# Two transformer layers on one core: the zero fill of the expert rows in one place, and an output projection one block later

## The edit

The condition on the fills changes: turn 2 issues all four, and turns 0 and 1 none. In the first layer, where a dense block is at work (`c` from 0 to 6), `out_b(c + 1)` comes after `up(c, 2)` and no longer before it.

```diff
@@ TensorE, first layer, for c in TURNS: for i in range(HT0):
-                    if i == 2 and isB(c + 1):
+                    if i == 2 and isB(c + 1) and not isF(c):
                         out_b(c + 1)
...
                     if isF(c):
                         up(c, i)
+                        if i == 2 and isB(c + 1):
+                            out_b(c + 1)
                         if i >= 2:
                             down(c, i - 2)
@@ ScalarE, second layer, end of turn(c, ...)
-                if isinstance(c, int) and c < 3:
-                    clear(c)
-                    if c == 2:
-                        clear(3)
+                if isinstance(c, int) and c == 2:
+                    for i in range(4):
+                        clear(i)
```

## The computation

```python
x = x + ga * _L0_attn_ref(h, ...)      # layer 0: linear attention with memory, x is 4 x 1024 x 256
h = _layernorm(x) * (1 + cb) + sb
x = x + gb * _L0_ffn_ref(h, ...)       # two experts by top-1, plus a shared dense block of 1024 hidden units
h = _layernorm(x) * (1 + ca) + sa      # layer 1, with its own modulation
x = x + ga * _L1_attn_ref(h, ...)      # windowed attention over channels
h = _layernorm(x) * (1 + cb) + sb
x = x + gb * _L1_ffn_ref(h, ...)       # 16 experts, top-2, with a capacity:
    expert_inputs = zeros((E, C, d)).at[idx_flat, pos_c].add(x_pair)
    expert_outputs = vmap(_mlp)(expert_inputs, w_gate, w_up, w_down)
```

## Where the time went without the edit

| what | before |
|---|---|
| device time, median of 3 (lowest to highest) | 1313.01 us (1310.95 to 1315.63) |
| the profiled execution: its own time, and its span | 1310.51 us, 1308.8 us |
| TensorE busy, VectorE busy, ScalarE busy | 1126.3 us (86%), 793.3 us (61%), 632.8 us (48%) |
| issues of the four fills on ScalarE's queue, start | 621.82, 651.31, 686.92 and 687.50 us |
| first-layer projection at 158.20 us: TensorE idle before it, until | 1.04 us, ScalarE's copy of the combined heads |
| `b_exp`, once in each turn of the second layer's attention: first to last start | 617.4 to 823.6 us, 8 times |

### Profiler output for the unedited kernel

How to read it: one execution, slowest core, us unless ns; L and a number is a source line. 1 busy time by engine, 2 the same in 40 slices (tenths; PEclk the granted TensorE clock), 3 DMA queues, 4 the chain that set the end, 5 groups by cost and what they waited for, 6 DMA issues and landing times. The chain is left out here.

```text
span 1308.8 us, 21988 instructions
## 1 busy us (share of the span) xinstructions
PE 1126.3 (86%) x7590; PEld 1027.0 (78%) x7590; DVE 793.3 (61%) x1749; ACT 632.8 (48%) x1203; POOL 501.7 (38%) x382
## 2 busy tenths in 40 slices
PE   3889999999999999636678888748997999999995
PEld 3668888889899999625566777636886999999995
DVE  2478777776344343266677888656554666666662
ACT  3456666644566666422534334323443555555552
POOL 1321112212000000166652323212765488888886
PEclk9879999999999999858888888659997999999998
DMA  8111110000667766320999400043554567777753
GB/s 277 33 33 49 39 43 17 13 28 23 201 215 237 232 215 207 134 86 29 128 116 132 63 16 17 33 140 106 186 187 146 139 153 168 171 175 158 171 94 41
DMA packets 143299, 152.13 MB, mean 116 GB/s; under 512 B 13631, under 2 KB 134175, under 8 KB 143219
## 3 DMA queue, kind: packets, MB, share of 16 engines
q1 hardware_dynamic: 99458, 105.80, 25.4%
q0 software_dynamic: 21600, 34.04, 12.4%
q10 hardware_dynamic: 22160, 11.25, 7.8%
HBM read 68.45 MB, written 46.81 MB: 88 GB/s over the span
## 5 line engine op out<-in xcount | busy, mean ns | idle before, releaser
L2332 POOL DMA_INDIRECT out<-expert_out,ew_idx x80 | 141.3, 1766 | 34.6 <-issue 20.4
L244 PE MATMUL Y<-f_hS,sw 128*128 128x256 f32 (+1 forms) x400 | 133.7, 334 | 0.4 <-DMA sw<-rw 0.4
L949 DVE TENSOR_TENSOR f_parts<-f_hid,f_parts 128x256 fp32r<-128x256 f32 x136 | 57.8, 425 | 118.5 <-ACT f_parts L677 118.5
L245 PE MATMUL Y<-f_hS,sw 128*128 128x256 f32 (+1 forms) x400 | 127.2, 318 | 0.0
L246 PE MATMUL Y<-f_hS,sw 128*128 128x256 f32 (+1 forms) x400 | 126.7, 317 | 0.0
L244 PE MATMUL X<-expert_hin,ew_h 128*128 128x320 f32 (+1 forms) x384 | 120.1, 313 | 2.4 <-DVE expert_hin L1935 1.7
L245 PE MATMUL X<-expert_hin,ew_h 128*128 128x320 f32 (+1 forms) x384 | 119.1, 310 | 0.0
L246 PE MATMUL X<-expert_hin,ew_l 128*128 128x320 f32 (+1 forms) x384 | 118.9, 310 | 0.0
L2341 POOL DMA_INDIRECT ew_gains<-batch_gates,ew_batch x80 | 88.9, 1111 | 42.0 <-issue 22.6
L674 ACT ACTIVATE f_hid<-Y,b1of 128x256 f32<-128x256 f32 x136 | 64.5, 474 | 65.2 <-PE Y L246 25.8
L481 POOL DMA_INDIRECT ffn_rows<-b_h,slots x32 | 33.5, 1047 | 152.7 <-DVE slots L819 145.4
(11 more groups left out here) (406 smaller groups left out, 3590.1 us busy)
## 6 DMA issues: line engine op xcount, KB each, us to landing
sw<-rw SPq DMA_DIRECT2D x68, 512.0 KB, 5.0
expert_rows<-zeros ACTq DMA_DIRECT2D x4, 2580.0 KB, 26.6
ew_rows<-expert_rows SPq DMA_DIRECT2D x16, 645.0 KB, 4.5
ew_raw<-in_L_ffn_w_gate SPq DMA_DIRECT2D x16, 352.0 KB
ew_raw<-in_L_ffn_w_up SPq DMA_DIRECT2D x16, 352.0 KB
a_xn<-ffn_rows SPq DMA_DIRECT2D x17, 256.0 KB, 4.6
ffn_out<-f_gated SPq DMA_DIRECT2D x17, 256.0 KB, 4.4
staging<-in_L_ffn_w SPq DMA_DIRECT2D x8, 512.0 KB, 3.7
```

Of the source, the lines that this page charges most:

```text
L244: pe.matmul(out, wh, xh, start=start, stop=False)
L245: pe.matmul(out, wh, xl, start=False, stop=False)
L949: v.tensor_tensor(hidl2[:, n % 6], hid2[:, n % 4], hidh2[:, n % 6].bitcast(F32), ALU.subtract).then_inc(pv_lo, 1)
L2332: pool.indirect_dma_start(dram["out"], bass.IndirectOffsetOnAxis(idx[:, un.q, j:j + 1], 0), sw.out[:, un.q, j, :], None, compute_op=ALU.ad ...
```

## Measured

Slower: a run takes 2.8% more time than it did.

The changed kernel takes 1348.99 us (median of 4 runs, 1346.82 to 1351.96) where the kernel before takes 1312.16 us (4 runs): slower, ratio 1.0278, 95% interval 1.0249 to 1.0306, about 37 us. The profiled execution has a span of 1350.2 us, for 1308.8 before.

What follows compares the result with a forecast made beforehand. It took TensorE to bound the first layer and a chain through TensorE, VectorE and ScalarE the second layer's attention. 1313 + 44 (hold) - 4 (projection) + 1 (clock) = 1354 us, range 1333 to 1368.

Steps and rivals of the forecast that it cites:

- The hold for two further fills: ScalarE's queue, end of turn 2: third and fourth fill each wait for room, freeing ScalarE about 48 or 30 us later.
- the first branch: ScalarE's queue drains at the pace of landing, some 24 us a fill, so ScalarE comes free about 48 us later.
- That nearly all of it reaches the end: Second layer's attention: the next turn needs ScalarE's split and copies, so nearly all the delay reaches the end; taken as 44 us.
- its two branches: ScalarE free about 48 us later at the pace of landing, or about 30 us later at 15 us a fill.
- That turns 0 and 1 get back little by losing their fills: Second layer's first two turns: little gain, as each fill was issued beside other work and no wait named them.
- The projection behind the third dense block: First layer: TensorE gets a dense block while ScalarE copies the combined heads; about 4 us returned over seven turns.
- A microsecond for TensorE's clock after the pause: After ScalarE's pause in the second layer: 1 us added for TensorE's clock.

## Afterwards

### Why the prediction was right, and where its terms were off

**The main cause.** The change made the kernel 37 us slower because four fills in a row, issued by ScalarE, hold ScalarE's own queue while earlier fills drain. In the changed kernel the second to fourth issue took 54.5 us, ScalarE stood idle for 51.58 us with nothing but the issue to wait for, and the turn with the pause, from one exponential to the next, took 67.59 us where it had taken 28.56. With three fills in a row this turn took 49.82 us and the kernel 1334.9 us; with the same four on SyncE's idle queue the turn took 27.83 us and the kernel 1307.6 us, below the 1313.9 of before beside it. The bytes moved are not the cause: with only the projection moved, the turn behind this one took 28.41 us while two fills drained under it, and 28.40 us without fill traffic, when SyncE had issued the fills earlier.

**The hold for two further fills.** The prediction took it from the one long issue of before (14.94 us for the second of two) that the third and fourth would each wait for room. At the pace of landing, some 24 us, ScalarE would come free 48 us later than before; at 15 us each, 30 us later. The wait was right and the pace of the first branch too long: the two issues took 21.3 and 19.8 us, and counted from turn 2's exponential ScalarE came free 39.7 us later than before (59.33 us for 19.66). The 26.6 us to land that stood behind the pace, given for a fill by itself, are the median of four fills, two of them back to back; the two that ran alone landed after 25.3 and 25.4 us. The kernel before held a nearer figure: its two fills in a row landed at 714.8 and 734.2 us, 19.4 us apart. In the changed kernel the pace was 19.8 us a fill, in a repetition 20.8, with the fills moved and the projection as before 21.8.

**That nearly all of it reaches the end.** Right. The prediction took 44 us for it, a value between its two branches that no row gave; the turn grew by 39.03 us in the profile, 42.2 in the repetition (70.77 less 28.56). This term put the forecast of 1354 us about 5 us above the measured 1349, and would have put it further off if the projection's gain had not been set too high as well. TensorE and VectorE soon ran out of work: they stood 43.76 and 43.54 us for ScalarE's split of the heads (`b_zpairs`), its first operation of a turn.

**That turns 0 and 1 get back little by losing their fills.** Right, and the runs show how little. In the profile these turns even took 3.83 us more. But they took 72.38 us with only the projection moved, which leaves a fill in each, and 72.39 with only the fills moved, which takes both away; 65.97 in the kernel before, and 65.96 in the changed kernel with pieces of twice the length, again with and without fills. What goes with the length is TensorE's granted clock, not the traffic: both short executions were granted 1.00, the upper level (2.4 GHz) throughout, in the stretch from turn 0's exponential to the next split of the heads, the six longer ones 0.79 to 0.86, so a part of it at the lower (1.2 GHz). What made the clock differ is open. That stretch as windows of the kernel before (1.00, 18.70 us):

```profile
617.41:636.11 18.70, 14.35 (x84) 12.03 (x83) 11.13 (x27) 9.83 (x22) 12.36 (x9) 1.00 0.88 116
```

and of the kernel with only the fills moved (0.86, 24.49 us):

```profile
616.51:641.00 24.49, 19.11 (x90) 16.43 (x89) 13.62 (x27) 9.84 (x23) 17.26 (x12) 0.86 0.11 31
```

The clock is the column before the last two, the DMA share and GB/s. The faster of the two stretches is the one with DMA engines at 0.88.

**The projection behind the third dense block.** The prediction gave it 4 us over seven turns, from gaps of about 1 us in the earlier turns and 0.1 us in the later ones. The gap did close (1.05 to 0.27 us in one stretch of 35 us), but between 60 and 306 us TensorE was busy for only 2.1 us more, and the projection moved alone brought 2.2 us, ratio 0.9984 with an interval up to 1.0000. So the term was about twice what was measured; the interval reaches to 4.2 us, so 4 us is not excluded.

**A microsecond for TensorE's clock after the pause.** Too small to be seen: in the turn behind the pause the granted clock was 0.94, in the same turn of before 0.93, and from turn 3's exponential to the end the changed kernel took 597.47 us for 596.86, the other executions 594.79 to 597.89, with a pause or without.

**What another issuing engine saves.** The Trainium skill says in "DMA: Bandwidth & Descriptors", under "Issuing engines are not separate DMA queues", that issuing on several engines at once saves only the issuing engine's time to start a transfer, "which is usually small relative to the DMA itself". The first half agrees with the runs: on SyncE the fills still took 24.0 us apiece (578.6 to the last landing at 674.7 us), and what was saved is ScalarE's time. The second half does not hold here for fills behind others: the third and fourth issue took 19.8 to 23.6 us each where the fills drained in 19.8 to 21.8 us apiece.

### What to carry to other kernels

In this kernel the engine that issued large transfers back to back paid for them in its own instruction stream: the first issue took 0.65 us, the second 13.34, the third 21.3 and the fourth 19.8, near the 19.8 us in which one fill drained. Spread such transfers at least that far apart (29 and 36 us apart, as before the change, the issues took 0.6 us each), or give them to an engine that has nothing to do meanwhile. Look in the timeline for an issue that takes many microseconds and for idle time that only "issue" ends. One such row of before, with the 19.4 us between the landings of two fills in a row, gives an estimate of 39 us for two more fills; 39.7 were measured.

### What the runs showed of the hardware that was not expected

- Twice the piece, 1032 bytes for 516, raised the rate at which the fills reach DRAM from about 134 GB/s (10.57 MB in 79.0 us) to 201 GB/s (in 52.5 us). The Trainium skill's "DMA: Bandwidth & Descriptors" gives, under "Specifications", 512 bytes as the least transfer for line rate; here 516 bytes were far from the rate that 1032 reached.
- An issue from ScalarE ended when its queue had drained to some level, 6000 to 6700 packets of fills in pieces of 516 bytes (the kernel before and the change) and 4100 to 4300 in pieces of 1032, whether it was the second, third or fourth in a row.
- The same four fills drained at 19.8, 20.8 and 21.8 us each in three executions of kernels that issue them alike. The cause is open.
- The first two turns of the second layer's attention took about 66, 70 or 72.4 us, with TensorE's granted clock in their first stretch at 1.00 in the shortest and 0.79 to 0.86 in the longer ones, whatever the fills did. The change's own profile had 3.83 us of its difference from this.
